# Extra expert tiles read W2 in place, at an address held in a TensorE register

## The diff under test

The block's order becomes W1, b1, b2, W2, and only the first three are copied (322 KB). Fifteen places hold all the copies of a pass, so none is used twice in a pass. The matmuls with W2 of an extra tile read `blocks` at an offset computed from a register of TensorE that holds the expert's number. The fifteen numbers of a pass are loaded at once, on SyncE before the first copy and on TensorE ahead of the pass. In the second pass four copies, not two, are issued ahead of the rows.

```diff
--- before.py
+++ after.py
@@ -48,10 +48,10 @@
 
 ID, ROW, WIDE = D, D + 4, D + 4 + D
 WIDTH = (D, WIDE)
-W1, W2, B1, B2, BLOCK = 0, F, 2 * F, 2 * F + FC, 2 * F + FC + D
-STAGED = 2 * E * F // BLOCK
-SPARED = 7 * TT * D // 2 // BLOCK
-RING = STAGED + SPARED
+
+W1, B1, B2, W2, BLOCK = 0, F, F + FC, F + FC + D, 2 * F + FC + D
+COPY = W2
+STAGED = 2 * E * F // COPY
 XIN = 15
 FIRST_ROWS = 9
 YB = 10
@@ -80,8 +80,8 @@
 
         stage = sb("stage", [P, 2 * E * F])
         spare = sb("spare", [P, 28 * S])
-        ring = [stage[:, r * BLOCK:(r + 1) * BLOCK] for r in range(STAGED)] \
-            + [spare[:, r * BLOCK:(r + 1) * BLOCK] for r in range(SPARED)]
+        copies = [stage[:, r * COPY:(r + 1) * COPY] for r in range(STAGED)] \
+            + [spare[:, r * COPY:(r + 1) * COPY] for r in range(NX - STAGED)]
         blocks = sb("blocks", [P, E, BLOCK])
         w1, w2 = blocks[:, :, W1:W1 + F], blocks[:, :, W2:W2 + F]
         b1raw, b2raw = sb("b1raw", [E * FC, P]), sb("b2raw", [P, E, D])
@@ -133,7 +133,7 @@
         row_no, tile_no, token_no = sb("row_no", [P, P], FP16), sb("tile_no", [P, TT, NT]), sb("token_no", [P, TT])
         row_hot, tile_hot = sb("row_hot", [P, TT, P], FP16), sb("tile_hot", [P, TT, NT], FP16)
         source = sb("source", [P, NT], I32)
-        te = sb("te", [P, 2, NX], I32)
+        te = sb("te", [P, 2, NX + 1], I32)
 
         xin = sb("xin", [P, XIN, WIDE])
         xt = sb("xt", [P, 3, P])
@@ -190,7 +190,7 @@
         L = [{n: sem(f"f{f}_{n}") for n in ("xt_done", "xt_copied", "h_done", "act_relu", "dve_relu", "y_done", "y_evac", "y_added")}
              for f in range(2)]
         xin_ready = [[sem(f"xin{f}_ready{u}") for u in range(XIN)] for f in range(2)]
-        block_ready = [sem(f"block_ready{u}") for u in range(RING)]
+        block_ready = [sem(f"block_ready{x}") for x in range(NX)]
         stored = [[sem(f"f{f}_stored{u}") for u in range(YB)] for f in range(2)]
         x1_ready = sem("x1_ready")
         n2_ready, nt_done, nt_copied = sem("n2_ready"), sem("nt_done"), sem("nt_copied")
@@ -207,7 +207,11 @@
         group = lambda i: slice(GT * i, GT * i + GT)
         def tile_weights(t):
 
-            return blocks[:, t] if t < E else ring[(t - E) % RING]
+            return blocks[:, t] if t < E else copies[t - E]
+
+        def load_experts(f, engine):
+
+            return nc.values_load_multi_w_load_instructions(te[0:1, f, 0:NX], engines=[engine], min_val=0, max_val=E - 1)[1]
 
         on_act = lambda t: t % 2 == 0
 
@@ -234,13 +238,10 @@
                 for i, b in enumerate((bq_d, bk_d, bv_d, bo_d)):
                     sp.dma_start(bias_rows[:, i, :], b.rearrange("(a n) -> a n", a=1).to_broadcast([P, D])).then_inc(wa_in, 16)
 
-            def weights(f, x):
-
-                if x >= RING:
-                    sp.wait_ge(L[f]["y_evac"], E + x - RING + 1)
-                e = sp.value_load(te[0:1, f, x:x + 1], min_val=0, max_val=E - 1)
-                sp.dma_start(ring[x % RING], blocks[:, bass.ds(e, 1), :].rearrange("p a w -> p (a w)")
-                             ).then_inc(block_ready[x % RING], 16)
+            def weights(expert, x):
+
+                sp.dma_start(copies[x], blocks[:, bass.ds(expert[x], 1), 0:COPY].rearrange("p a w -> p (a w)")
+                             ).then_inc(block_ready[x], 16)
 
             def rows_in(t):
 
@@ -260,12 +261,13 @@
                              w2_d[e].rearrange("(c p) d -> p c d", p=P)).then_inc(w_in[1][e], 16)
 
             sp.wait_ge(routed, 1)
+            expert = load_experts(0, mybir.EngineType.SP)
             sp.wait_ge(bias_ready, 1)
             for arrived in chain(*w_in):
                 sp.wait_ge(arrived, 16)
             sp.wait_ge(xin_ready[0][FIRST_GATHERS - 1], 16)
             for x in range(EARLY):
-                weights(0, x)
+                weights(expert, x)
             attention_loads()
             late = iter(range(EARLY, NX))
 
@@ -273,23 +275,24 @@
                 sp.wait_ge(L[0]["y_evac"], t + 1)
                 sp.dma_start(sorted_d[0][t * P:(t + 1) * P, :], ybuf[:, t % YB, :]).then_inc(stored[0][t % YB], 16)
                 for x in islice(late, 0 if t % 4 == 3 else 1):
-                    weights(0, x)
+                    weights(expert, x)
 
             sp.wait_ge(y_in[-1], 16 * NORM1[-1][1])
             sp.dma_start(sorted_d[1].rearrange("(p k) w -> p k w", p=P),
                          empty_row[:].rearrange("p (a w) -> p a w", a=1).to_broadcast([P, NT, WIDE])).then_inc(filled, 16)
 
             sp.wait_ge(routed, len(PARTS) + 1)
-            for x in range(2):
-                weights(1, x)
+            expert = load_experts(1, mybir.EngineType.SP)
+            for x in range(4):
+                weights(expert, x)
             for p, (f, t0, t1) in enumerate(PARTS):
                 if f == 1:
                     sp.wait_ge(dispatched[p], 16 * (t1 - t0))
             for t in range(FIRST_ROWS):
                 rows_in(t)
             late = iter(range(FIRST_ROWS, NT))
-            for x in range(2, NX):
-                weights(1, x)
+            for x in range(4, NX):
+                weights(expert, x)
 
                 for t in islice(late, 2 if x >= NX // 2 else 1):
                     rows_in(t)
@@ -549,8 +552,20 @@
                         fill_narrow()
                 ins.then_inc(source_done, 1)
 
-            def ffn(f):
+            def extra_experts(f):
+
+                pe.wait_ge(routed, 1 if f == 0 else len(PARTS) + 1)
+                return load_experts(f, mybir.EngineType.PE)
+
+            def ffn(f, expert):
                 s = L[f]
+
+                def second_weights(t, c):
+
+                    v = slice(W2 + c * D, W2 + (c + 1) * D)
+                    if t < E:
+                        return blocks[:, t, v]
+                    return blocks[:, bass.ds(expert[t - E], 1), v].rearrange("p a n -> p (a n)")
 
                 def turn(t):
 
@@ -573,20 +588,19 @@
                             pe.wait_ge(w_in[0][t // 2], 16)
                     else:
                         x = t - E
-                        pe.wait_ge(block_ready[x % RING], f * moved(NX - 1 - (NX - 1 - x) % RING, RING) + moved(x, RING))
+                        pe.wait_ge(block_ready[x], 16 * (f + 1))
                     for c in range(FC):
                         ins = MM(h_ps[t % 3][:, c, :], w[:, W1 + c * P:W1 + (c + 1) * P], xt[:, t % 3], start=True, stop=True)
                     ins.then_inc(s["h_done"], 1)
 
                 def second(t):
-                    w = tile_weights(t)
                     if f == 0 and t < E:
                         pe.wait_ge(w_in[1][t], 16)
                     hidden_ready(t)
                     if t >= 2:
                         pe.wait_ge(s["y_evac"], t - 1)
                     for c in range(FC):
-                        ins = MM(y_ps[t % 2], hid[:, t % 3, c, :], w[:, W2 + c * D:W2 + (c + 1) * D],
+                        ins = MM(y_ps[t % 2], hid[:, t % 3, c, :], second_weights(t, c),
                                  start=(c == 0), stop=(c == FC - 1))
                     ins.then_inc(s["y_done"], 1)
 
@@ -606,9 +620,10 @@
             pe.wait_ge(b1_in, 16)
             T(b1_ps, b1raw[:], ident32[0:E * FC, 0:E * FC]).then_inc(b1_turned, 1)
             fill_wide(4)
+            expert = extra_experts(0)
             find_sources()
             fill_wide(5)
-            ffn(0)
+            ffn(0, expert)
             fill_wide(5)
 
             def turn_batch(b):
@@ -698,11 +713,12 @@
             rank_tokens(3)
 
             fill_wide(4)
+            expert = extra_experts(1)
             pe.wait_ge(dispatched[2], 16 * (PARTS[2][2] - PARTS[2][1]))
             fill_wide(2)
             pe.wait_ge(dispatched[3], 16 * PER_BATCH)
             fill_wide(2)
-            ffn(1)
+            ffn(1, expert)
 
 
         @block.vector
@@ -860,7 +876,7 @@
                 dve.wait_ge(dve_step, k)
                 k = signal(V.tensor_tensor(slot3[:, 0:n], slot1[:, 0:n], onehot[:, 0:n], ALU.mult))
                 if p == 0:
-                    V.tensor_scalar(te[:, f], te_sum[p][:], float(E - 1), None, ALU.min)
+                    V.tensor_scalar(te[:, f, 0:NX], te_sum[p][:], float(E - 1), None, ALU.min)
                 yield
                 dve.wait_ge(dve_step, k)
                 k = signal(V.tensor_reduce(posf[:, 0:m], by_expert(slot3, p).rearrange("p e t -> p t e"), AX.X, ALU.add))
@@ -957,7 +973,7 @@
                 yield
                 dve.wait_ge(dve_step, k)
                 if p == len(PARTS) - 1:
-                    V.tensor_scalar(te[:, f], te_sum[p][:], float(E - 1), None, ALU.min).then_inc(routed, 1)
+                    V.tensor_scalar(te[:, f, 0:NX], te_sum[p][:], float(E - 1), None, ALU.min).then_inc(routed, 1)
                 yield
 
             def run(levels):
```

## The program it belongs to

```python
def _L0_ffn_ref(x, wr, br, W1, b1, W2, b2):
    B, T, D, F, E = (4, 256, 128, 512, 8)
    keys = jnp.einsum('btd,d->bt', x, wr) + br
    expert_idx = jnp.mod(jnp.floor(keys).astype(jnp.int32), W1.shape[0])
    out = jnp.zeros_like(x)
    for e in range(W1.shape[0]):
        h = jax.nn.relu(jnp.einsum('btd,df->btf', x, W1[e]) + b1[e])
        y = jnp.einsum('btf,fd->btd', h, W2[e]) + b2[e]
        out = jnp.where((expert_idx == e)[..., None], y, out)
    return out
x = L0_attn_x                                  # 8 x 256 x 128, float32
x = x + 0.5 * _L0_ffn_ref(_layernorm(x), ...)
x = x + _L0_attn_ref(_layernorm(x), Wq, bq, Wk, bk, Wv, bv, Wg, bg, Wo, bo)
x = x + 0.5 * _L0_ffn_ref(_layernorm(x), ...)
```

## Where the time went without the edit

| what | value |
|---|---|
| median of 3 runs | 216.47 us (215.27 to 216.51) |
| the profiled execution: its time, its span | 216.01 us, 214.1 us |
| TensorE matmul busy, weight load busy | 157.0 us (73%), 126.5 us (59%) |
| granted TensorE clock, both FFN passes (30 to 70 us, 160 to 205 us) | 1.00 |
| TensorE busy from 160 to 205 us | 43.95 of 45.00 us |
| copies of blocks | 30, 578.0 KB each, 3.9 us (stage) and 4.3 us (spare) from issue to landing |
| bytes moved by DMA | 38.86 MB |
| first two copies of the second pass, issue | from 152.97 us, 1.72 us |

### One profiled run, no edit

How to read it: one execution, slowest core, us unless ns; L and a number is a source line. 1 busy time by engine, 2 the same in 40 slices (tenths; PEclk the granted TensorE clock), 3 DMA queues, 4 the chain that set the end, 5 groups by cost and what they waited for, 6 DMA issues and landing times.

```text
span 214.1 us, 3740 instructions
## 1 busy us (share of the span) xinstructions
PE 157.0 (73%) x1063; PEld 126.5 (59%) x1063; DVE 119.4 (56%) x613; ACT 73.2 (34%) x231; POOL 94.2 (44%) x115
## 2 busy tenths in 40 slices
PE   0008999999969898667999974204869999999910
PEld 0003449999968782234778752102329999999910
DVE  1798912534447430356898898898303646556520
ACT  2019005353425220046756662311015353433400
POOL 8050077777300002788841303777700355463750
PEclk9999999999999999999999997555899999999995
DMA  4999615959897641111129701122488999888000
GB/s 120 305 363 303 199 32 190 366 133 376 162 387 273 248 158 34 53 37 37 37 80 317 205 0 37 39 100 100 177 277 255 312 335 300 295 305 304 3 5 0
DMA packets 28133, 38.86 MB, mean 181 GB/s; under 512 B 3381, under 2 KB 21722, under 8 KB 28113
## 3 DMA queue, kind: packets, MB, share of 16 engines
q1 hardware_dynamic: 23248, 31.83, 44.1%
q0 software_dynamic: 2752, 5.74, 9.6%
q10 hardware_dynamic: 2112, 1.05, 1.6%
HBM read 12.06 MB, written 9.25 MB: 100 GB/s over the span
## 4 chain that ended last, share of the span: by engine, by line
PE 45%; DVE 18%; DMA 11%; POOL 11%; issue 6%; SPq 3%; ACT 1%; POOLq 1%
PE bank L578 16%; PE bank L589 15%; POOL yin L361 5%; DMA spare<-blocks 3%; PE bank L528 3%; DVE norm L733 2%; DMA rows<-in_L_attn_x 2%; POOL rs L347 2%; PE bank L560 2%; POOL sorted L372 2%; DMA sorted<-rows,pos 2%; PE bank L638 2%; DMA stage<-blocks 1%; DVE stats L727 1%; PE bank L629 1%
## 5 line engine op out<-in xcount | busy, mean ns | idle before, releaser
L381 POOL DMA_INDIRECT out<-ybuf,xin x23 | 22.6, 983 | 30.3 <-DVE ybuf L1078 25.7
L528 PE MATMUL bank<-ident 128*128 128x512 f32 x52 | 28.1, 688 | 5.3 <-DMA yin<-sorted,pos 3.1
L441 ACT ACTIVATE xt<-bank 128x128 f32<-128x128 f32 x46 | 13.0, 286 | 54.9 <-PE bank L560 53.3
L354 POOL DMA_INDIRECT xin<-y,source x23 | 22.2, 966 | 20.4 <-DVE source L996 13.7
L361 POOL DMA_INDIRECT yin<-sorted,pos x16 | 16.5, 1030 | 31.4 <-DMA sorted<-ybuf 27.6
L539 PE MATMUL bank<-onehot,ones 128*128 128x128 bf16 (+3 forms) x4 | 0.9, 220 | 29.6 <-DVE onehot L814 29.6
L528 PEld LDWEIGHTS bank<-ident 128*128 128x128 f32 x52 | 10.9, 222 | 19.4 <-issue 11.6
L418 ACT ACTIVATE rows<-rows,shift,rstd 128x128 f32<-128x128 f32 x32 | 12.7, 480 | 26.9 <-DVE shift L768 26.9
L372 POOL DMA_INDIRECT sorted<-rows,pos x16 | 15.7, 978 | 13.5 <-DVE pos L869 9.1
L1062 DVE TENSOR_SCALAR hid<-bank,blocks 128x128 f32<-128x128 f32 x32 | 9.0, 345 | 20.7 <-PE bank L578 20.7
L578 PE MATMUL bank<-xt,stage 128*128 128x128 f32 x144 | 19.2, 276 | 1.3 <-DMA stage<-blocks 0.9
(11 more groups left out here) (174 smaller groups left out, 319.9 us busy)
## 6 DMA issues: line engine op xcount, KB each, us to landing
stage<-blocks SPq DMA_DIRECT2D x18, 578.0 KB, 3.9
spare<-blocks SPq DMA_DIRECT2D x12, 578.0 KB, 4.3
sorted<-empty_row SPq DMA_DIRECT2D x1, 2990.0 KB, 13.2
xin<-sorted SPq DMA_DIRECT2D x23, 130.0 KB, 3.3
blocks<-in_L_ffn_W SPq DMA_DIRECT2D x4, 512.0 KB, 7.9
blocks<-in_L_ffn_W SPq DMA_DIRECT2D x8, 256.0 KB, 8.1
sorted<-ybuf SPq DMA_DIRECT2D x23, 64.0 KB, 3.0
rows<-in_L_attn_x SPq DMA_DIRECT2D x4, 256.0 KB, 3.8
```

The source lines that it names most:

```text
L354: G.indirect_dma_start(xin[:, t % XIN, 0:D], None, y_d, bass.IndirectOffsetOnAxis(ap=source[:, t:t + 1].bitcast(U32), axis=0)).then_inc(xi ...
L381: G.indirect_dma_start(out_d.rearrange("b s d -> (b s) d"), bass.IndirectOffsetOnAxis(ap=xin[:, t % XIN, ID:ID + 1].bitcast(U32), axis=0), ...
L441: A.activation(xt[:, t % 3], xt_ps[t % 2], ACT.Copy).then_inc(s["xt_copied"], 1)
L528: MM(bank[3][:].rearrange("p (a n) -> p a n", a=4), ident32[:], ident32[:].rearrange("p (a n) -> p a n", a=1).to_broadcast([P, 4, P]), sta ...
```

## Forecast, written ahead of the run

It took TensorE as the bound, running tiles back to back except for two late copies in the first pass. 216.5 - 2.7 (those waits) + 1.0 (second pass's later row read) = 214.8 us, 8 times in 10 between 212.8 and 222.0.

## Measured

The edit cost 2.5% of the run time.

The kernel after the change took 221.39 us as a median, the one before 215.87 us in the same session: a ratio of 1.0254, 95% interval 1.0209 to 1.03. It became slower by 2.5%. The profiled execution has a span of 218.3 us, against 214.1 us.

A forecast was written before the change was run, and what follows sets the result against it.

The forecast's parts named there:

- the price of loading the expert numbers: Before the first copy and TensorE's source search: one load took 0.41 us, 0.83 us with its check and address.
- stalls by register addresses: TensorE's sequencer stalls at every second W2 matmul: 0.3 us a tile over 30 tiles, 9 us, about 224 us; no own chance.
- loaded together I take some 1 to 3 us: Fifteen expert numbers loaded before the first copy and, on TensorE, before the source search: some 1 to 3 us.
- 1.0 us in the sum: Second pass: the longer load and four copies may push the first row read, issued at 157.20, back by about 1 us.
- The gain of 2.7 us in the first pass: First FFN pass: TensorE's waits for two late copies, 1.8 us and 0.9 us, go away; 216.5 to about 213.8.
- the late copy issued at 54.85: First pass, copy into spare: 578 KB took 6.02 us, TensorE waited 1.8 us; at 322 KB it would land near 57.5.
- The other late copy: First pass, copy into stage: TensorE waited 0.9 us; said to wait for a place of the ring, which goes away.

## Review

### Why the prediction was wrong

The prediction said 0.8% faster; the kernel became 2.5% slower. The direction fell with one term of the sum, the price of loading the expert numbers. The measured 221.39 us lie within the stated range of 212.8 to 222.0, but by luck: the one way to slower that the prediction priced was stalls by register addresses, and they did not occur.

**The main cause.** Loading the fifteen expert numbers of a pass at once brings fifteen range checks with it, on SyncE and on TensorE, in both passes, ahead of the work that starts a pass. A check is a 147 ns instruction on registers and an 18 ns assertion, 0.25 us with the gaps, so 3.8 us for fifteen, behind a load of 1.6 to 2.3 us. With only the checks left out on both engines, the same change took 0.9889 of the kernel before (0.981 to 0.9968) where with them it took 1.0254 (1.0209 to 1.03). That is shown, not argued: nothing else differs between these two kernels. What follows from the checks, TensorE idle and then running at a lower clock, is part of these numbers.

**The step that failed: "loaded together I take some 1 to 3 us", and 1.0 us in the sum.** The load and its checks took 5.4 us on SyncE in the second pass, and a block of the same kind on TensorE was on the path of the first pass, for which the sum has no term of its own. There TensorE sat idle for 5.36 us ahead of the source search (the small matmuls that find which token goes to which row), and the first transpose moved from 31.06 to 36.16. Only 2.14 us of this are time in which all data were there: before, the search ran from 23.31 to 26.83 beside VectorE's writing of its data, and now it runs behind it, from 28.62 to 31.8, at a granted clock of 0.50. In the second pass the first transpose moved from 159.34 to 163.55. The price of a check was there to be read in the kernel before: after a 0.41 us load on SyncE, its chain has a 0.16 us and a 0.02 us piece with gaps up to the address at 54.75, about 0.3 us:

```profile
54.48 0.16 SPq L241
...
54.69 0.02 SPq L241
```

That share does not shrink when the loads are put together; fifteen times it is over 4 us. The prediction added load and check to 0.83 us and then let both shrink. The Trainium skill's page "DMA: Bandwidth & Descriptors", section "Latency and other measured facts", gives a floor of about 600 ns for one tensor load. In the trace before, a load of one number took 637 ns as a median, near that figure, but between 265 and 924, so it is no floor here. One load of fifteen numbers took 1622 to 2282 ns, so the load did get cheaper than fifteen single ones (by the median, an estimate of 15 x 637 ns = 9.6 us), and the checks hardly did.

**TensorE's side was taken as free.** The prediction priced the load in the second pass only on SyncE. With the checks left out on SyncE alone the kernel stayed at 1.0252: TensorE came out of its own checks 4.9 us after the rows that its next work waits for had landed, and the eight instructions of filling work (matmuls that only keep it busy) that stand ahead of the pass then took 5.39 us. Before, four of the eight ran while the last rows were still under way, and only four, 1.98 us, behind them:

```profile
153.56 1.98 PE L528 MATMUL bank<-ident 128*128 128x512 f32 x4 [0.55 <-DMA sorted<-rows,pos]
157.17 1.98 PE L528 MATMUL bank<-ident 128*128 128x512 f32 x4 [1.63 <-DMA sorted<-rows,pos]
```

With no checks on either engine the eight took 3.90 us at a granted clock of 1.00; after its idle time TensorE ran them in part at 0.50. So the checks cost TensorE more than their own length. With the checks left out on TensorE alone the kernel came to 1.0065, with the first pass 4.9 us earlier and the second pass held by SyncE. The two engines' checks overlap in the second pass, so removing either does not free it.

**The gain of 2.7 us in the first pass: right in place, wrong in cause.** The prediction took 2.7 us off the first pass, for two copies that TensorE had waited for, 1.8 and 0.9 us. From its first transpose to its last evacuation the first pass got 4.3 us shorter (80.34 - 31.06 = 49.3 us before, 81.11 - 36.16 = 45.0 us after), and no copy is waited for any more; three further waits of 0.4 us went as well. The prediction put the gain down to copies of 322 KB in place of 578 KB, and only in part to the number no longer loaded ahead of each copy. With whole 578 KB blocks and only SyncE's load at once, the pass ended 3.6 us earlier than before and no copy was waited for either. With the smaller copies and the registers on TensorE as well, and no checks, it ended at 75.89 against 76.70: 0.8 us lie between the two. What went is in SyncE's queue, where copies and stores are issued one after the other: a number's load, check and address stood ahead of each copy and of the stores behind it, 0.83 us ahead of the late copy issued at 54.85. No run has the smaller copies alone, so whether they would have done it by themselves stays open.

The other late copy did not wait for its place in the ring, as the prediction read it. The place was free when the first extra tile was evacuated at 51.6 us, and the copy was issued at 70.84, behind a store at 69.09 and the load of its number at 69.91:

```profile
51.58 0.30 DVE ybuf L1072
...
69.09 0.77 SPq L274
...
69.91 0.55 SPq L241
...
70.84 3.11 DMA stage<-blocks
```

In the run with the ring kept and the numbers loaded at once, it was issued at 63.31 and not waited for.

**Where the balance lies.** The first pass lost 5.1 us at its start and won 4.3 us back; its last stores landed faster (1.51 us in place of 2.41 us), so the expert numbers of the second pass were written at 152.0 as against 152.1. The 4.2 us by which the span of the profiled execution grew (218.3 - 214.1) are those of the second pass, which had no wait for copies to win back. The medians lie 5.5 us apart (221.39 - 215.87); no trace shows where the rest arises.

### What to carry to other kernels

When many small steps are put together, take the price of one apart first: what is shared (a load) shrinks, what is done for each item (a check) is multiplied by the count, and the sum stands where the batch is put. Put it on the path only if it fits into the wait that is there: in the kernel before, the sorted rows were still on their way for 5.0 us after the expert numbers of the second pass were written (152.1 to 157.1). That nearly hid the load and its copies without the checks (the second pass lost 0.8 us), and not with them (4.3 us). When two engines do the same batch side by side ahead of the same work, freeing one need not free that work: without SyncE's checks the second pass still lost 4.4 us, without TensorE's 6.0 us. A run that frees both is needed to see the cause.

### What the runs showed of the hardware that was not expected

So the second pass took 58.5 us from its numbers to its end there, against 56.8 us with the checks on both engines, although its first transpose came no later after the numbers (11.5 us in both).
